# ScalarE's order in the last slot of a graph: layer 1's relu and exp, then the base rows

## The edit

In the last slot (RANK_AT = 7) of every graph but the first, ScalarE took base rows 4 to 7 of the graph ahead before layer 1's relu and exp. Now it takes relu and exp first, then the square of cs, then the base rows. Slot 6 stays as it is: base rows 0 to 3 come last there too (NORM_AT = 6, BASE_AT = {6: rows 0 to 3, 7: rows 4 to 7}). SyncE's order is not touched: in slot 7 it issues the load of cs, then the four base writes, then the loads of xa (up to graph b + 2), the write of y, and the load of x.

```diff
-                    if S == RANK_AT and not first:
-                        for t in BASE_AT[S]:
-                            s.act_base(e, b - 1, t)
                     act_layer1(e, b, S)
                     if S in SQUARE_AT:
                         act_square(e, b * (NT // 2) + SQUARE_AT[S])
-                    if S == NORM_AT and not first:
+                    if S >= NORM_AT and not first:
                         for t in BASE_AT[S]:
                             s.act_base(e, b - 1, t)
```

## The computation

```python
def per_graph(x, a):
    h = gat_layer(x, a, W0, a_self0, a_neigh0, b0)
    return gat_layer(h, a, W1, a_self1, a_neigh1, b1)   # softmax(leaky_relu(.) - 1e10 * (1 - a)) @ feat, then elu
x = x + xattn(ctx_512, layernorm(x))                    # layernorm(x) serves as the mask
z = layernorm(x)
logits = (z @ Wr + br)[..., 0]
weights, idx = top_k(logits, 128)                       # per graph
out_l = gelu(z[tokens] @ W1 + b1) @ W2 + b2
x = x + (z with softmax(weights) * out_l added at tokens)
```

## Where the time went without the edit

| | |
|---|---|
| median of 3 runs | 1007.48 us (1000.34 to 1008.62) |
| profiled execution | 1002.99 us, span 1001.5 us, mean granted clock 0.871 |
| PE busy | 713.3 us, 71% |
| DVE busy | 577.2 us, 58% |
| ACT busy | 349.3 us, 35% |
| POOL busy | 148.8 us, 15% |
| chain that ended last | PE 39%, issue 19%, DVE 14%, DMA 12%, POOL 8%, ACT 5% |

### One profiled run, no edit

The page is one execution under the profiler, slowest core; times in us unless marked ns, Lnnn a source line. Parts: engine busy times, 40 slices in busy tenths (PEclk is TensorE's granted clock), DMA queues, the critical chain, the costliest instruction groups (busy, mean ns, idle before and its releaser), DMA issues.

```text
span 1001.5 us, 10574 instructions
## 1 busy us (share of the span) xinstructions
PE 713.3 (71%) x3410; PEld 607.3 (61%) x3410; DVE 577.2 (58%) x1407; ACT 349.3 (35%) x597; POOL 148.8 (15%) x139
## 2 busy tenths in 40 slices
PE   0044964499147893448976359998999899999993
PEld 0043854487046672437765347987878687888892
DVE  8352947267484685747496339793444443535672
ACT  5113630355003652026325332552424040413460
POOL 0313011422313041140401600002000000000000
PEclk9999995699657797558997579999999899999997
DMA  8602750369421898035987993476314041514650
GB/s 252 147 6 100 271 44 0 54 186 210 36 18 36 326 319 121 0 53 199 275 265 266 274 269 123 156 244 232 117 52 147 22 147 32 157 43 147 194 164 25
DMA packets 106350, 143.41 MB, mean 143 GB/s; under 512 B 19987, under 2 KB 79411, under 8 KB 106293
## 3 DMA queue, kind: packets, MB, share of 16 engines
q1 hardware_dynamic: 96564, 115.44, 39.6%
q0 software_dynamic: 9728, 27.30, 11.6%
HBM read 115.42 MB, written 27.30 MB: 143 GB/s over the span
## 4 chain that ended last, share of the span: by engine, by line
PE 39%; issue 19%; DVE 14%; DMA 12%; POOL 8%; ACT 5%; SPq 1%; ACTq 0%; DVEq 0%; POOLq 0%
PE ps L703 16%; PE ps L685 16%; DMA fw<-in_L_ffn_W_dram 3%; POOL twice L1039 3%; ACT x L293 3%; POOL x L236 2%; DMA x<-in_x_dram 2%; DVE bn L248 2%; DMA cx<-in_ctx_dram,ctx_list 2%; DVE ps L251 2%; PE ps L954 2%; POOL cx L1120 1%; POOL next_index L1127 1%; DMA twice<-argmax 1%; DMA out_dram<-x 1%
## 5 line engine op out<-in xcount | busy, mean ns | idle before, releaser
L703 PE MATMUL ps<-fxT_hi,fw_hi 128*128 128x512 f32 (+2 forms) x352 | 123.3, 350 | 15.6 <-DVE fw_lo L539 15.6
L703 PE MATMUL ps<-fxT_lo,fw_hi 128*128 128x512 f32 (+2 forms) x352 | 122.6, 348 | 0.0
L703 PE MATMUL ps<-fxT_hi,fw_lo 128*128 128x512 f32 (+2 forms) x352 | 122.4, 348 | 0.0
L685 PE MATMUL ps<-fw_hi,hid_hi 128*128 128x512 f32 x256 | 104.6, 409 | 11.3 <-DVE fx L612 9.0
L685 PE MATMUL ps<-fw_hi,hid_lo 128*128 128x512 f32 x256 | 102.7, 401 | 0.0
L685 PE MATMUL ps<-fw_lo,hid_hi 128*128 128x512 f32 x256 | 102.6, 401 | 0.0
L954 PE MATMUL ps<-w_hi,hT_hi 128*128 128x512 f32 x256 | 101.9, 398 | 0.0
L954 PE MATMUL ps<-w_lo,hT_hi 128*128 128x512 f32 x256 | 101.5, 397 | 0.0
L954 PE MATMUL ps<-w_hi,hT_lo 128*128 128x512 f32 x256 | 101.4, 396 | 0.0
L1062 PE MATMUL ps<-upper,diag 128*128 128x8 f32 x64 | 14.3, 362 | 116.5 <-DVE upper L1056 116.5
L649 ACT ACTIVATE fw_hi<-fw 128x1024 fp32r<-128x1024 f32 x44 | 46.1, 1048 | 140.9 <-PE ps L685 140.9
(11 more groups left out here) (217 smaller groups left out, 1494.8 us busy)
## 6 DMA issues: line engine op xcount, KB each, us to landing
fw<-in_L_ffn_W_dram SPq DMA_DIRECT2D x88, 512.0 KB, 4.5
xa<-in_x_dram SPq DMA_DIRECT2D x32, 512.0 KB, 7.7
x<-in_x_dram SPq DMA_DIRECT2D x6, 2048.0 KB, 13.1
out_dram<-x SPq DMA_DIRECT2D x24, 512.0 KB, 4.1
layer_rows<-y SPq DMA_DIRECT2D x16, 512.0 KB, 8.4
x<-in_L_xattn_W_dram SPq DMA_DIRECT2D x8, 512.0 KB, 9.0
cs<-in_ctx_dram SPq DMA_DIRECT2D x16, 256.0 KB, 4.1
x_last<-in_x_dram SPq DMA_DIRECT2D x2, 2048.0 KB, 10.9
```

The lines of the kernel that those rows point to most:

```text
L685: ins = e.matmul(ps[:, 2 + r % 2], hids[w][:, j, b * P:(b + 1) * P], w2s[x][:, j, h * HALF:(h + 1) * HALF], start=(j == 0 and n == 0), sto ...
L703: ins = e.matmul(ps[:, j % 2, at], w1s[w][:, j % 2, kk], fxT[x][:, kk, at], start=(kk == 0 and i == 0), stop=(kk == KD - 1 and i == 2))
```

## Measured

Run time went up by 0.82%.

The changed kernel is slower by 0.8%: the ratio of its time to that of the kernel before is 1.0082 (95% interval 1.0061 to 1.0102). Its median is 1012.85 us (1008.23 to 1015.74, 16 runs); the kernel before, run beside it, has 1004.47 us. That is 8.4 us; the profiled executions differ by 9.0 us (spans of 1010.5 and 1001.5 us).

What follows compares the result with a forecast made beforehand. The prediction took the chain of waits from ScalarE's base rows through their writes to the next x load as the limit, not TensorE. 10.4 us plus 2 to 3 us, about 12.5 on 1007.5, trimmed for slack, gave 1019 us, range 1009 to 1026.

Steps and rivals of the forecast that it cites:

- The prediction's mechanism: Slot 7: the square, put ahead of base rows 4 to 7, waits some 3.6 us for cs, a wait hidden before.
- cs lands near 335.9 us: Slot 7: SyncE issues cs at 331.76 us, behind base writes 0 to 3; its load takes 4.1 us at the median.
- relu, exp and the square by themselves take about 1.6 us: ScalarE, slot 7: work put ahead of base rows 4 to 7, without the wait for cs; about 1.6 us.
- all that stands behind the writes moves by 5.2 us: Middle graphs: the next xa loads, last layer_rows write and x load each slip 5.2 us per graph, 10.4 us in all.
- chain of waits: Runs from ScalarE's base rows to their writes, to the next load of x (14.20 us), and on.
- VectorE's y and the token gathers come some 4 us earlier: Last graph: this eases the DMA queues while the slip holds up the FFN's weight loads; net loss 2 to 3 us.
- The sum of 12.5 us: Whole kernel: 10.4 us from the two middle graphs plus a net 2 to 3 us in the last.

## Review

### Why the prediction was right on the cause and too high on the size

The prediction's mechanism held: the change puts the square of cs (a small tile that SyncE loads in the same slot) ahead of base rows 4 to 7, the load of cs is issued too late for it, and ScalarE idles in the chain that ends last. A stage below is the time from one graph's first base row to the next graph's; the last runs from graph 3's first base row to the weight tile that the FFN's first pass waits for.

**The main cause is that uncovered wait.** In the changed kernel ScalarE stands idle for 3.43, 3.54 and 3.43 us ahead of the square in graphs 1, 2 and 3, and base rows 4 to 7 wait behind it. With the square moved behind the base rows, and relu and exp still ahead of them, the kernel took 1.0001 times the time of the kernel before (interval 0.9983 to 1.0019). With the load of cs issued one slot earlier and ScalarE's order unchanged it took 1.0002 (0.9981 to 1.0023). With the square alone put ahead of the base rows in the kernel before, it took 1.0101 (1.0068 to 1.0134). So relu and exp first is neutral to within 0.2%, and the square ahead of its data is the loss.

**Forecast: cs lands near 335.9 us, ScalarE waits some 3.6 us, and base rows 4 to 7 come 5.2 us late.** Right. The square started at 335.98, the wait was 3.43 us, and the fifth base row started at 336.61 instead of about 331.3; counted from the graph's first base row that is 5.1 us late.

**Forecast: relu, exp and the square by themselves take about 1.6 us, all of which delays the base rows.** Right as busy time; as a delay that reaches the end it was priced too high. With relu and exp ahead of the base rows (1.0 us of it) the kernel was as fast as before. With the square there too, its data loaded a slot earlier, the time was also the same, but that kernel's stages measured +2.3, -2.3 and -0.1 us, so a cost in graph 1 was offset by what the earlier load won in graph 2. Why 1.0 us is free can be read from the writes: base rows leave ScalarE at 512 KB in 1.13 us, or about 460 GB/s, while the queues moved 362 GB/s from 466.0 to 475.7 us in graph 2 of the kernel before. The writes pile up behind the rows, and a small delay of the rows fits into the pile. With relu and exp ahead of the base rows and the square behind, graph 2's x load started 15.28 us after the first base row (461.96 to 477.24), against 15.35 us (460.38 to 475.73) in the kernel before, and in graph 1 it started 14.89 us after it, against 14.56.

**Forecast: all that stands behind the writes moves by 5.2 us in each of the two middle graphs, 10.4 us together.** This is the step that failed, by its size: the stages grew by 3.6 and 2.7 us, 6.3 us together. In graph 2 the last base row's write landed 3.81 us after the row was made, where it had taken 6.25 us, since the first four writes had drained while ScalarE waited. The x load moved by 2.8 us after the first base row (18.13 against 15.35), and the stage grew by 2.7. In graph 1 the x load moved by 4.4 us and the stage grew by 3.6, and there the path ran by the loads of xa (tiles of x for the graph after next), which the forecast had among the things behind the writes, and not by the load of x, on which its chain of waits ended. GpSimd was done with x and stood 23.40 us more, until the list of argmaxes had been written, which comes from the loads of xa; SyncE issued that write 3.3 us later after the first base row than before. With the xa loads put ahead of the late writes, x landed as early as in the kernel before, 28.5 us after the first base row, and the stage was still 2.3 us longer.

**Forecast: in the last graph VectorE's y and the token gathers come some 4 us earlier, for a net loss of 2 to 3 us.** The gathers came only 0.7 us earlier (11.47 us after the first base row against 12.16). VectorE makes the last y at once now, but then stands until TensorE has picked the chosen rows, 2.16 us in this line of its timeline in the changed kernel:

```profile
551.68 0.16 DVE L347 COPY chosen<-ps 128x5 f32<-128x5 f32 x1 [2.16 <-PE ps L341]
```

The net loss was still smaller, 1.4 us. SyncE issued the first FFN weights 20.9 us after the first base row instead of 14.2, which is 6.7 us late. The weight tile that ScalarE waited for landed 54.96 us after the first base row, against 53.52, so most of the lateness was made up on the queues. They had moved 230 GB/s from the first base row to the issue of the y write at 556.3 us (338 GB/s in the first 14.2 us of this stage before), then 376 GB/s until 562.7 us and 295 GB/s on average until 578.8 us.

**Forecast: 1019 us, 1.1% over the 1007.48 us then known.** Measured: 1012.85 us, 0.8% over the kernel before in the same set of runs, within the range of 1009 to 1026. The sum of 12.5 us should have been about 8: 3.6 + 2.7 + 1.4 = 7.7 us. The likeliest outcome had been slower by over 1% (chance 0.58), and the measured one has the next chance, 0.38; the forecast was set too far out, by taking the slip of ScalarE as the slip of everything behind it. That the time fell inside the range is owed to its width below 1019 as well as to the mechanism.

The stages are read from one profile of each kernel, and two things stay open. Of the 9.0 us between the two profiled executions, some 1.3 us lie outside these three stages (0.2 ahead of the first, the rest in the FFN), and the same stretch of the FFN was also 1.0 and 2.0 us longer in the two kernels that were as fast as the one before, so the difference there can't be put down to the change. And in graph 1 it isn't shown why xa was late: with the xa loads put ahead of the late writes, 1.3 of the 3.6 us came back and the whole kernel was still 1.0071 times as long (1.0043 to 1.0098), so their place in SyncE's order is a part of it, and the load of x on the same queues may be the rest.

### What to carry to other kernels

Before moving a small operation ahead of a long block on the same engine, look at when its input is issued and lands. This square showed no wait in the profile before only because 4.64 us of base rows covered it; the order of issues on the DMA queue has to move with the order of work. And a slip of the producer isn't yet a slip of the end: where the transfers behind it already queue, price the slip by the landing of the last transfer. And where the chain shows a long "issue" on an engine, ask that engine's timeline what ended the wait: in graph 1 it was the write of the argmaxes, and not the load of x that stands ahead of it in the chain.

### What was not expected of the hardware

The 256 KB loads of cs took 3.9 to 4.0 us from issue to landing in these slots, with four writes of 512 KB issued in the 3.8 us ahead of each, and 2.7 us at the least elsewhere in the changed kernel. The view of cs in it:

```profile
DMA to landing us min/median/max: 2.7/4.0/14.2
```

The Trainium skill's fit for one DMA issued by GpSimd ("DMA: Bandwidth & Descriptors", section "Anatomy of one DMA — SWDGE (gpsimd) path") is 2.0 us plus bytes by 436 GB/s, which as an estimate for 262,144 bytes is 2.6 us. These loads are issued by SyncE; the shortest of them, 2.7 us, is close to it. Those in question are 1.3 to 1.4 us longer, and the measurement decides. Against the shortest load, 1.2 to 1.3 us of each wait is time that the load took longer in this place; that the writes beside it are the cause isn't shown.

1.0 us of extra work between the two blocks of base rows cost nothing measurable: with relu and exp alone there the ratio was 1.0001, and the fifth base row came 5.5 us after the first, where it was some 4.5. With relu, exp and the square there, its data in time, the fifth row came 6.1 us after and the ratio was 1.0002; as that kernel also loaded cs earlier, it doesn't show that 1.6 us is free by itself.
